# Wide attention with its projection tiles handled in pairs over two PSUM banks

## What was changed

Tiles of q, k, v and output are projected and read in pairs: a job is two tiles in two neighbouring PSUM banks, and the ring has two such pairs (four banks) where it had three single ones; the fourth bank comes from the weighed values, which keep one instead of two. All jobs are now early ones, one in a slot: slots 0, 1, 5 and 6 of a unit rotate a pair, slots 2 and 7 do a pair of v, slot 3 both output tiles, slot 4 none. The scale is multiplied into a second pair of cos and sin tables for q, so the row maxima are taken negated and go to the exponentials directly. The product with cos is written to the q or k tile itself, and GpSimd adds the crossed products to it in place.

```diff
-        scores, turned, weighed, prj = banks[:, 0:2, :], banks[:, 2, :], banks[:, 3:5, :], banks[:, 5:8, :]
+        scores, turned, weighed = banks[:, 0:2, :], banks[:, 2, :], banks[:, 3, 0:T]
+        prj = banks[:, 4:8, :].rearrange("p (s n) x -> p s n x", s=2)
...
-            if j in (3, 4):
-                return ([("o", u - 1, j - 3)] if u else []), []
-            a, b = {0: (("k", 0), ("k", 1)), 1: (("k", 2), ("k", 3)), 2: (("v", 0), ("v", 1)), 5: (("q", 0), ("q", 1)),
-                    6: (("q", 2), ("q", 3)), 7: (("v", 2), ("v", 3))}[j]
-            return ahead(u + 1, a), ahead(u + 1, b)
+            if j == 3:
+                return ([("o", u - 1, 0)] if u else []), []
+            job = {0: ("k", 0), 1: ("k", 1), 2: ("v", 0), 5: ("q", 0), 6: ("q", 1), 7: ("v", 1)}.get(j)
+            return (ahead(u + 1, job) if job else []), []
...
-                    here, before = at[job], order[at[job] - 3] if at[job] >= 3 else None
-                    into = prj[:, here % 3, :]
+                    here, before = at[job], order[at[job] - 2] if at[job] >= 2 else None
+                    into = prj[:, here % 2]
...
-                    if i >= 2:
-                        pe.wait_ge(s_okept, i - 1)
+                    if i >= 1:
+                        pe.wait_ge(s_okept, i)
...
-                            act.activation(v[:, u % 2, n, :], prj[:, at[job] % 3, :], ACT.Copy).then_inc(s_vkept, 1)
+                            act.activation(v[:, u % 2, 2 * n:2 * n + 2, :], prj[:, at[job] % 2], ACT.Copy).then_inc(s_vkept, 1)
...
-                        pool.tensor_tensor(qk["qk".index(kind)][:, u % 2, h, :], straight[:, n % 2, :], crossed[:, n % 2, :],
-                                           ALU.add).then_inc(s_pos, 1)
+                        rotated = qk["qk".index(kind)][:, u % 2, 2 * i:2 * i + 2, :].rearrange("p h t -> p (h t)")
+                        pool.tensor_tensor(rotated, rotated, crossed[:, n % 2, :], ALU.add).then_inc(s_pos, 1)
...
+                dve.tensor_scalar(cos_q[:, :], cos[:, :], scale, None, ALU.mult)
+                own.link(dve.tensor_scalar(sin_q[:, :], sin[:, :], scale, None, ALU.mult))
...
-                            dve.tensor_tensor(m.xT[:, n, t], m.xT[:, n, t], x, ALU.add).then_inc(s_added, 1)
+                            dve.tensor_tensor(m.xT[:, :, t], m.xT[:, :, t], x, ALU.add).then_inc(s_added, 1)
...
-                            dve.tensor_tensor(pair(straight[:, r % 2, :]), pair(x), cos[:, :].unsqueeze(1).broadcast_to([P, 2, T]), ALU.mult)
+                            dve.tensor_tensor(into, x, c[:, :].unsqueeze(1).broadcast_to([P, 4, T]), ALU.mult)
...
-                                last = dve.tensor_tensor(pair(crossed[dst, r % 2, :]), pair(x[src, :]),
-                                                         sin[src, :].unsqueeze(1).broadcast_to([64, 2, T]), ALU.mult)
+                                last = dve.tensor_tensor(cr[dst], x[src], s[src, :].unsqueeze(1).broadcast_to([64, 4, T]), ALU.mult)
...
-                            last = dve.tensor_reduce(top[:, i % L1_ITEMS, nt:nt + 1], scores[:, i % 2, cols], AX.X, ALU.max)
-                        own.link(last)
-                        dve.tensor_scalar(bias[:, i % L1_ITEMS, :], top[:, i % L1_ITEMS, :], -scale, None, ALU.mult).then_inc(s_bias, 1)
+                            last = dve.tensor_reduce(bias[:, i % L1_ITEMS, nt:nt + 1], scores[:, i % 2, cols], AX.X, ALU.max, negate=True)
+                        last.then_inc(s_bias, 1)
```

More of the change, by code:

```diff
@@ L997, in attention_wide_heads @@
         cos, sin = st.sb("cos", [P, T]), st.sb("sin", [P, T])
-        parts = m.tok[:, :, :].rearrange("p t c -> p (t c)").rearrange("p (n r x) -> p n r x", n=2, x=HALF)
-        straight, crossed = parts[:, 0], parts[:, 1]
-        top, bias, total, rtot = (st.sb(n, [P, L1_ITEMS, 2]) for n in ("top", "bias", "total", "rtot"))
+        crossed = m.tok[:, :, :].rearrange("p t c -> p (t c)").rearrange("p (s x) -> p s x", s=2)
+        cos_q, sin_q = st.sb("cos_q", [P, T]), st.sb("sin_q", [P, T])
+        tables = {"q": (cos_q, sin_q), "k": (cos, sin)}
+        bias, total, rtot = (st.sb(n, [P, L1_ITEMS, 2]) for n in ("bias", "total", "rtot"))
         (own_dve, loaded, s_prj, s_rot, s_pos, s_vkept, s_added, s_scores, s_bias, s_exp, s_inverse, s_norm, s_turned, s_moved, s_out,
@@ L1012, in jobs_of @@
             if slot < 0:
-                return [(kind, 0, n) for n in range(G) for kind in "kqv"], []
-            if j in (3, 4):
-                return ([("o", u - 1, j - 3)] if u else []), []
-            a, b = {0: (("k", 0), ("k", 1)), 1: (("k", 2), ("k", 3)), 2: (("v", 0), ("v", 1)), 5: (("q", 0), ("q", 1)),
-                    6: (("q", 2), ("q", 3)), 7: (("v", 2), ("v", 3))}[j]
-            return ahead(u + 1, a), ahead(u + 1, b)
+                return [(kind, 0, n) for n in range(2) for kind in "kqv"], []
+            if j == 3:
+                return ([("o", u - 1, 0)] if u else []), []
+            job = {0: ("k", 0), 1: ("k", 1), 2: ("v", 0), 5: ("q", 0), 6: ("q", 1), 7: ("v", 1)}.get(j)
+            return (ahead(u + 1, job) if job else []), []
         order = [job for slot in range(-1, SLOTS) for part in jobs_of(slot) for job in part]
@@ L1037, in _ @@
                     freed = 2 * (g - 2) + 1
-                    sp.wait_ge(s_prj, at["v", freed, 3] + 1)
+                    sp.wait_ge(s_prj, at["v", freed, 1] + 1)
                     for n in range(3):
                         sp.dma_start(weights.tiles[n][:, g % 2], weights.group(n, g)).then_inc(weights.loaded[2 * n + g % 2], 16)
-                    sp.wait_ge(s_prj, at["o", freed, 1] + 1)
+                    sp.wait_ge(s_prj, at["o", freed, 0] + 1)
                     sp.dma_start(weights.tiles[3][:, g % 2], weights.group(3, g)).then_inc(weights.loaded[6 + g % 2], 16)
@@ L1055, in multiply @@
                     if kind == "o":
[L1056 to L1060, removed]
-                        for ct in range(CT):
[L1062 to L1067, removed]
+                        pe.wait_ge(s_okept, (u + 1) * L1_ITEMS)
+                    for half in range(2):
+                        i = 2 * n + half
+                        if kind == "o":
+                            for h in range(G):
+                                last = pe.matmul(into[:, half], w_o[:, g % 2, h, i * P:(i + 1) * P], oT[:, u % 2, h, :], start=h == 0, stop=h == G - 1)
+                            continue
+                        for ct in range(CT):
+                            if kind == "v":
+                                last = pe.matmul(into[:, half], m.hT[:, ct, u % 2 * HALF + i * P:u % 2 * HALF + (i + 1) * P], w_v[:, g % 2, ct, :],
+                                                 start=ct == 0, stop=ct == CT - 1)
+                            else:
+                                w = w_q if kind == "q" else w_k
+                                last = pe.matmul(into[:, half], w[:, g % 2, ct, i * P:(i + 1) * P], m.hT[:, ct, t], start=ct == 0, stop=ct == CT - 1)
                     last.then_inc(s_prj, 1)
@@ L1074, in score @@
                     if b == 0:
-                        pe.wait_ge(s_pos, max(nth["q", u, h], nth["k", u, h]) + 1)
+                        pe.wait_ge(s_pos, max(nth["q", u, h // 2], nth["k", u, h // 2]) + 1)
                     q, k = (x[:, u % 2, h, b * T:(b + 1) * T] for x in qk)
@@ L1092, in weigh @@
                     pe.wait_ge(s_moved, i + 1)
-                    if i >= 2:
-                        pe.wait_ge(s_okept, i - 1)
+                    if i >= 1:
+                        pe.wait_ge(s_okept, i)
                     if h == 0 and b == 0:
-                        pe.wait_ge(s_vkept, nth["v", u, 3] + 1)
+                        pe.wait_ge(s_vkept, nth["v", u, 1] + 1)
                     v_h = [v[:, u % 2, 2 * b + mt, h * P:(h + 1) * P] for mt in range(2)]
-                    pe.matmul(weighed[:, i % 2, 0:T], v_h[0], probsT[:, i % 2, 0:T], start=True, stop=False)
-                    pe.matmul(weighed[:, i % 2, P:T], v_h[1], probsT[:, i % 2, T:3 * P], start=False, stop=True).then_inc(s_out, 1)
+                    pe.matmul(weighed, v_h[0], probsT[:, i % 2, 0:T], start=True, stop=False)
+                    pe.matmul(weighed[:, P:T], v_h[1], probsT[:, i % 2, T:3 * P], start=False, stop=True).then_inc(s_out, 1)
                 for slot in range(-1, SLOTS):
@@ L1129, in _ @@
                             last = act.activation(probs[:, i % 2, cols], scores[:, i % 2, cols], ACT.Exp, bias=bias[:, i % L1_ITEMS, nt:nt + 1],
-                                                  scale=scale, accum_out=total[:, i % L1_ITEMS, nt:nt + 1])
+                                                  accum_out=total[:, i % L1_ITEMS, nt:nt + 1])
                         last.then_inc(s_exp, 1)
@@ L1149, in _ @@
                         act.wait_ge(s_out, i + 1)
```

(23 more changed lines are left out.)

## What the kernel has to compute

```python
q = split_heads(hidden_states @ wq)
k = split_heads(hidden_states @ wk)
v = split_heads(hidden_states @ wv)
...
q = _apply_rotary(q, cos, sin)    # [x1*cos - x2*sin, x2*cos + x1*sin]
k = _apply_rotary(k, cos, sin)
...
valid = (k_pos > q_pos - WINDOW) & (k_pos <= q_pos)
attn = jnp.einsum('bhqd,bhkd->bhqk', q, k) * scale      # scale = 128 ** -0.5
attn = jnp.where(valid, attn, neg)
attn = jax.nn.softmax(attn, axis=-1)
out = jnp.einsum('bhqk,bhkd->bhqd', attn, v)
...
return out @ wo
```

## The kernel as it stood

| | |
|---|---|
| time before, median of 3 runs | 1788.21 us (1786.09 to 1790.25) |
| the profiled execution's own time | 1786.95 us |
| its span | 1785.7 us |
| PE busy, over the span | 1186.8 us (66%) |
| DVE busy | 1066.3 us (60%) |
| ACT busy | 697.7 us (39%) |
| GpSimd (POOL) busy | 394.3 us (22%) |
| DVE rotations, first and last start | 422.5 us, 791.2 us |

### Profiler output for the unedited kernel

How to read it: one execution, slowest core, us unless ns; L and a number is a source line. 1 busy time by engine, 2 the same in 40 slices (tenths; PEclk the granted TensorE clock), 3 DMA queues, 4 the chain that set the end, 5 groups by cost and what they waited for, 6 DMA issues and landing times. The chain is left out here.

```text
span 1785.7 us, 18283 instructions
## 1 busy us (share of the span) xinstructions
PE 1186.8 (66%) x5548; PEld 779.5 (44%) x5548; DVE 1066.3 (60%) x2224; ACT 697.7 (39%) x1764; POOL 394.3 (22%) x340
## 2 busy tenths in 40 slices
PE   0028898488898889887567605053467756999965
PEld 0026666333455445454335502031445545666533
DVE  1658887425888889875462373829644324444446
ACT  1326778101566665567324242011122203444443
POOL 0002110002222222210037300600477712101012
PEclk9998999569999999988689857566699977999988
DMA  9200000300100100000539600051477750000000
GB/s 343 98 0 1 1 1 1 119 0 6 36 1 12 36 2 12 1 1 1 184 107 332 233 24 0 1 173 57 134 228 230 228 195 24 1 1 1 1 1 24
DMA packets 46035, 127.19 MB, mean 71 GB/s; under 512 B 8211, under 2 KB 13803, under 8 KB 43731
## 3 DMA queue, kind: packets, MB, share of 16 engines
q1 hardware_dynamic: 35187, 94.55, 15.6%
q0 software_dynamic: 10752, 31.47, 5.4%
HBM read 94.54 MB, written 31.85 MB: 71 GB/s over the span
## 5 line engine op out<-in xcount | busy, mean ns | idle before, releaser
L1336 POOL DMA_INDIRECT l_moe_got<-routed_rows,l_moe_get x96 | 98.0, 1021 | 252.5 <-DVE l_moe_get L1597 223.8
L528 PE MATMUL l_attn_banks<-l_attn_k,l_attn_q 128*128 128x256 f32 (+1 forms) x512 | 136.8, 377 | 0.9 <-DVE l_attn_v L755 0.9
L1162 POOL TENSOR_TENSOR l_attn_k<-tok 128x512 f32<-128x512 f32 x32 | 51.6, 1613 | 275.6 <-DVE tok L1189 275.6
L1611 DVE CAST l_moe_put<-l_moe_got 64x1 uint32<-64x1 f32 (+1 forms) x128 | 19.3, 151 | 154.8 <-ACT l_moe_half L1505 96.6
L1498 ACT ACTIVATE l_moe_xsT<-l_moe_banks 128x256 f32<-128x256 f32 x96 | 36.8, 383 | 178.5 <-PE l_moe_banks L1391 178.2
L1402 PE MATMUL l_moe_banks<-l_moe_xsT,l_moe_wt 128*88 128x128 f32 (+1 forms) x768 | 104.9, 282 | 0.0
L1345 POOL DMA_INDIRECT routed_out<-l_moe_y,l_moe_put x96 | 96.1, 1001 | 38.4 <-issue 23.8
L550 DVE TENSOR_REDUCE l_attn_top<-l_attn_banks 128x2 f32<-128x512 f32 x64 | 44.2, 691 | 92.5 <-PE l_attn_banks L528 92.5
L1129 ACT ACTIVATE l_attn_probs<-l_attn_banks,l_attn_bias 128x128 f32<-128x128 f32 (+1 forms) x128 | 52.8, 418 | 115.9 <-DVE l_attn_bias L1200 115.8
L570 ACT ACTIVATE l_attn_probs<-l_attn_banks,l_attn_bias 128x256 f32<-128x256 f32 x128 | 59.6, 470 | 98.4 <-DVE l_attn_bias L553 98.3
L528 PEld LDWEIGHTS l_attn_banks<-l_attn_k,l_attn_q 128*128 128x128 f32 x512 | 86.2, 197 | 23.5 <-issue 16.7
(11 more groups left out here) (354 smaller groups left out, 3113.4 us busy)
## 6 DMA issues: line engine op xcount, KB each, us to landing
l_moe_wt<-in_l_w_e SPq DMA_DIRECT2D x64, 304.0 KB, 3.8
l_moe_wt<-in_l_w_e SPq DMA_DIRECT2D x32, 512.0 KB, 5.1
routed_out<-gains_first_zeros SPq DMA_DIRECT2D x28, 512.0 KB, 14.1
l_moe_wt<-routed_out SPq DMA_DIRECT2D x8, 1024.0 KB, 4.8
l_moe_wt<-routed_out SPq DMA_DIRECT2D x8, 768.0 KB, 6.3
gains_kT<-in_fsideT SPq DMA_DIRECT2D x2, 1024.0 KB, 6.3
l1a_w_q<-in_l_w_q SPq DMA_DIRECT2D x4, 512.0 KB, 5.7
l1a_w_k<-in_l_w_k SPq DMA_DIRECT2D x4, 512.0 KB, 7.2
```

The costliest lines, as they stand in the source:

```text
L528: last = pe.matmul(into, q[:, nt * P:(nt + 1) * P], k[:, 0:cols.stop - cols.start], start=not self.causal, stop=True)
L1162: pool.tensor_tensor(qk["qk".index(kind)][:, u % 2, h, :], straight[:, n % 2, :], crossed[:, n % 2, :], ALU.add).then_inc(s_pos, 1)
L1336: pool.indirect_dma_start(got[:, u % RING, :], None, routed.rows, bass.IndirectOffsetOnAxis(ap=get[:, u:u + 1], axis=0)).then_inc(gathered ...
```

## Timing with the edit

Change in run time: +1.1%.

The changed kernel took 1808.62 us (median of 5 runs, 1803.57 to 1811.63), the kernel before 1790.25 us beside it (5 runs): a ratio of 1.0107, 95% interval 1.0083 to 1.0131. The change costs some 19 us.

The account below looks back on a forecast made before the run. DVE was taken to set the attention stage's pace, with PE close behind. Some 28 us of DVE work saved inside the slots, less 12 us given back, made 16 us: 1772 us, range 1757 to 1787.

Parts of the forecast that it names:

- what DVE saves: On DVE: 96 fewer rotation products save 14.9 us, the dropped bias instruction 13.8, eight fewer output additions 1.2.
- The single bank of the weighed values: One bank for weighed values costs little, as its copy follows the normalising at once.
- the sum of DVE's work as 28 us less: Of 30 us of work taken from DVE, some 28 us lie inside the slots and come off the pipeline.
- the giving back: Mainly in slot 3 with both output tiles: DVE waits 1.5 to 2 us in each of seven units, some 12 us.
- The pair of k or q: Ahead of DVE's reciprocal: it now stands behind a whole pair (3.7 us), not one tile (2.1); no cost given.
- The other side: PE waits longer ahead of transposes, 5 us more in each of seven units: 1795 us; slower by over 0.2% given 0.12.

Follow-up runs that it names:

- wide and narrow kernels: Changed kernel (wide) and kernel before (narrow), GpSimd's add cut to 8 columns, most crossed products left out: 1761.38 and 1759.45 us.

## Afterwards

### Why the prediction was wrong

The forecast was 1772 us (1757 to 1787), faster; the kernel took 1808.6, some 19 us slower than before.

**The main cause** is the handling of the jobs as pairs, all ahead of the transposes, with wide adds of GpSimd behind them: the paired jobs with their banks and order, still rotated tile by tile, cost some 25 us, more than twice the 11 us that the negated maxima gave. Step by step, by stage lengths of profiled executions: 422.6 us before; the negated maxima alone take 11.0 off (411.6); the jobs in pairs, still rotated tile by tile, add 24.6 (436.2); the wide products and wide adds add 6.8 more (443.0). The first is a gain, the second is the largest loss, and the third should have been a gain of its own. The third is small beside the scatter: by the times of all executions it is about 1 us (ratios 1.0101 and 1.0107 to the kernel before), and all that they show is that the 15 us of products saved brought nothing like 15 us.

**Right: what DVE saves.** The rotation products were to save 14.9 us and saved 14.6 (131.7 to 117.1). The bias instruction was to save 13.8, and put in alone it made the kernel 9 us faster (ratio 0.9948, 0.9931 to 0.9966). That DVE's time comes off this pipeline was right for work removed with the order kept. The single bank of the weighed values cost as little as forecast: PE stood 0.6 us in all ahead of those products.

**Wrong: the sum of DVE's work as 28 us less.** The forecast left out that GpSimd's adds stop the gain steps on DVE, before and after by different amounts. With the adds narrowed to 8 columns, the gain steps on DVE, which are unrelated to the attention and run beside it, fell from 202 to 142 us in the changed kernel and from 169 to 141 in the kernel before: the wide adds cost DVE 33 us more, over twice what the wide products saved. Before, the first tile's add ran beside the second tile's product, which it does not delay; a pair has one add, and it meets a gain step in its whole length. With the adds narrowed, the attention stage got 44.3 us shorter after the change and 26.5 before it, so 18 us of the difference hang on this. The Trainium skill (SBUF — State Buffer, section "SBUF: two separate sides") says that a DVE instruction with two SBUF inputs and a GpSimd instruction that reads SBUF take a shared port pair in turn, each for its whole instruction; the trace agrees, with 3.40 us for a step that takes 1.2 alone, beside an add of 2.35.

**Wrong: where the giving back was placed.** The forecast put 12 us on the slot with both output tiles, for waits of DVE. The waits came in just that size: ahead of the output additions of seven units DVE stood 12.0 us, and 0.7 before. They did not set the time: with the tiles split again they fell to 5.1 us, other waits grew, and the kernel took 1811.9 us (ratio 1.0127 to the kernel before, 1.0107 for the changed kernel), and with narrowed adds 1767.2 against 1761.4: that term is zero or of the other sign. The pair of k or q, named in one sentence and given no price, belongs to the large term: 24.6 us for the jobs in pairs. Even with GpSimd's adds narrowed in both, wide and narrow kernels were equal (1761.4 and 1759.5 us), so the 28 us that DVE saves brought nothing there; whether the pairs took them back, or PE, busy for 353.7 of the stage's 398.7 us, then set the pace whatever DVE did, is not shown. With the 18 us above they make up the miss: from 28 us of gain in DVE's work to 20 of loss in the stage.

**How the pairs cost it** is shown only in part. In the changed kernel PE's wait ahead of the transposes grew from 60.9 to 74.2 us, 13.3 of the 20.4. In the kernel with pairs rotated tile by tile, against the kernel with only negated maxima, PE waited 12 us longer ahead of the transposes and spent 10.4 us more on the same matmuls at a granted clock of 0.94 instead of 0.96; ACT's wait for the reciprocal rose from 28.0 to 92.1 us, while its wait for the row maxima fell from 105.3 to 63.4. That wait is not the price by itself: with GpSimd's adds narrowed ACT stood 77.5 us for the reciprocal in the wide kernel and 28.6 in the narrow one, and PE 40.8 and 44.6 us at the transposes. Both tiles early in the kernel before, nothing else, cost 13 us (ratio 1.0074, 1.0049 to 1.0099), but through waits for a projection bank (15.7 us) that the changed kernel hardly has. The reciprocal ahead of the pair made the changed kernel slower, 1826.4 us; DVE then stood 87.2 us for the exponentials and not 45.9. So the loss belongs to the early, paired jobs and neither to the output job nor to the single bank of the weighed values; how it divides between the order, the later start of the rotation and the uneven load of the slots (one has no job left) stays open.

**The other side, as it was named,** was 1795 us by longer waits of PE at the transposes. Those waits did grow (60.9 to 74.2 us), but not through the double output job, and the standstill beside GpSimd was not in it.

### What to carry to other kernels

Merging two instructions of an engine saves its fixed cost (0.155 us a pair here), but ask what ran beside the second half: work of another engine that was hidden behind it comes out whole at the end. In this pipeline one tile of rotation covered the wait for the exponentials; two tiles delayed the reciprocal, and none left DVE idle. Where one tile covers a wait, keep that grain until a run shows otherwise, and take first the savings that leave the order alone. A wait that a forecast names can be there in full and still not set the time: put the cause back and time it. When several small changes go into one kernel, time each: here one of them gained 9 us and was buried under the others.

### What the runs showed of the hardware

DVE steps with two SBUF inputs stood still beside GpSimd's add: scans of 256 elements took 0.66 us as a rule and up to 2.88 us in the changed kernel, at most 0.72 with the add narrowed to 8 columns. The rotation products, which read PSUM and SBUF, took 1.21 to 1.23 us throughout the changed kernel; in the kernel before 64 of the 192 ran beside an add and none took more than 0.70 us.

A wait of PE can be paid twice. The windows view of the kernel after, around a wait of 2.90 us ahead of the transposes at 611.1 us (PE busy first, the granted clock behind the engines):

```profile
608.00:610.00 2.00, 0.21 (x1) 0.00 (x0) 1.99 (x2) 0.00 (x0) 0.00 (x0) 1.00 0.00 0
610.00:611.00 1.00, 0.00 (x0) 0.00 (x0) 0.97 (x3) 0.74 (x3) 0.90 (x1) 1.00 0.00 0
611.00:612.00 1.00, 0.89 (x5) 0.87 (x6) 1.00 (x1) 1.00 (x3) 1.00 (x1) 0.85 0.00 0
612.00:613.00 1.00, 1.00 (x5) 0.85 (x5) 1.00 (x2) 0.98 (x2) 0.46 (x1) 0.50 0.00 0
613.00:614.00 1.00, 1.00 (x5) 0.91 (x4) 1.00 (x3) 0.99 (x2) 0.00 (x0) 0.50 0.00 0
614.00:615.00 1.00, 1.00 (x2) 0.41 (x2) 1.00 (x4) 1.00 (x2) 0.00 (x0) 0.50 0.00 0
615.00:616.00 1.00, 1.00 (x4) 0.51 (x3) 0.27 (x1) 0.98 (x3) 0.00 (x0) 0.94 0.00 0
```

The clock was still 1.00 while PE stood, fell to 0.50 (1.2 GHz) after it had gone back to work at 611.1 us, and was near full again between 615 and 616 us, with PE busy all the while. The Trainium skill (TensorE: Matmul & The Clock Gate, section "What's actually happening") says that the clock follows how busy the engine has lately been; these rows agree. Over most of the attention stage nearly the same matmuls (1,256 to 1,258 records) took 343.1 us at a mean clock of 0.97 (kernel before, adds narrowed), 358.4 at 0.94 (after) and 367.1 at 0.91 (after, output split). The last was the slowest of four executions of its kernel, with waits at the transposes as long as in the kernel after. The clock moves between executions of one kernel, too: over the whole program, fourteen executions of the kernel before had means of 0.853 (the longest, 1796.4 us) to 0.868 (the shortest, 1778.3). So a difference of a few us between two profiled executions can be the clock of that execution and not the change.
